# Attention with maxima further ahead, results turned on the chip, and the merge beside the last pair of heads

### Which function is being tuned?

```python
x = layernorm(x + block_sparse_attention(x))     # 4096 tokens, 16 heads of 16, blocks of 64
x = layernorm(x + top2_of_8_gelu_experts(x) + shared_gelu_ffn(x))
x = layernorm(recurrent_mixer_and_squared_relu_ffn(x))   # h = leaky_relu(rms(x) @ Wfc.T); x + scale * (h*h @ Wmlp.T)
x = layernorm(x + silu_experts(x))
# attention, block l of 64 queries: keys of blocks l-1, l, l+1 and of the first and last block;
# the first and the last block of queries see all 4096 keys (softmax over each row)
```

### What was edited?

The maxima of a pair now run 12 steps ahead of its steps (4 before, behind a whole pair of maxima alone), and the band steps of a pair come before its full ones. The maxima row is turned and laid in five pieces. Each result (17 per pair) is copied to `raw`, turned by TensorE, and copied by ScalarE or VectorE into `context`, which lies token by token on the chip; the scratch in DRAM, the `fold` product and `merge_heads` go. Division, addition of the input and the statistics run beside the steps of the last pair; normalising, turning into `xT` and the two stores come behind it.

```diff
     STEPS = FULL + DB
...
+    TOTAL = PAIRS * STEPS
+    LAST = PAIRS - 1
...
-        max_row = m.sb("max_row", [NBLK, P], F32R)
+        max_row = [m.sb(f"max_row{i}", [PB, P], F32R) for i in range(2)]
...
-        raw = [m.sb(f"raw{i}", [P, DB, 2 * BLK]) for i in range(2)]
-        raw_f = [m.sb(f"raw_f{i}", [2 * QG, 2 * BLK]) for i in range(2)]
-        halves = m.sb("halves", [P, 2 * BLK])
-        fold = m.sb("fold", [P, 2 * QG])
+        raw = [m.sb(f"raw{i}", [P, P]) for i in range(2)]
+        context = m.sb("context", [P, TT + 1, H, VW])
...
-            steps = []
-            for n in range(STEPS):
-                kinds = "bbbb" if LEAD <= n < LEAD + FULL else "bcb"
-                taken_now = [(kind, next(bands if kind == "b" else stretches, None)) for kind in kinds]
-                steps.append([u for u in taken_now if u[1] is not None])
+            kinds = ["bbb"] * 4 + ["bbbb"] * 8 + ["bbc"] * 8 + ["bbcc", "ccc", "ccc", ""]
+            steps, known, turned = [], 0, 0
+            for own in kinds:
+                units = []
+                if turned < 4 and known >= min(PB * (turned + 1), NBLK - 2):
+                    units.append(("t", turned))
+                    turned += 1
+                for kind in own:
+                    units.append((kind, next(bands if kind == "b" else stretches)))
+                    known += kind == "b"
+                steps.append(units)
+            steps[-1].append(("t", 4))
...
+        def maxima_of(g):
+            return divmod(g + LEAD, STEPS) if g + LEAD < TOTAL else None
+        def finished(g):
+            if g < 0:
                 return None
-            if i < STEPS - LEAD:
-                return p, i + LEAD
-            return (p + 1, i - (STEPS - LEAD)) if p + 1 < PAIRS else None
-        def steps():
-            for r in range(PAIRS + 1):
-                for i in range(STEPS):
-                    yield r if r < PAIRS else None, r - 1 if r > 0 else None, i
+            e, i = divmod(g, STEPS)
+            return e * OUTS + i if i < DB else e * OUTS + DB if i == STEPS - 1 else None
+        def results(g):
+            return 0 if g < 0 else g // STEPS * OUTS + min(g % STEPS + 1, DB) + (g % STEPS == STEPS - 1)
+        def kept(eng, w):
+            eng.wait_ge(kept_by[w % 2], w // 2 + 1)
+        def tiles_of(n):
+            return slice(2 * n, 2 * n + 2) if n < DB - 1 else slice(ENDS - 1, ENDS) if n == DB - 1 else slice(ENDS, ENDS + 1)
...
+            def results_read(g):
+                if results(g - 1) > 0:
+                    pe.wait_ge(o_out, results(g - 1))
+                for w in range(max(results(g - 2) - 2, 0), results(g - 2)):
+                    kept(pe, w)
...
+            def turn_out(w):
+                if w is None:
+                    return
+                pe.wait_ge(o_out, w + 1)
+                nc.tensor.transpose(o_ps[:, (1 + w % 2) * P:(2 + w % 2) * P], raw[w % 2][:, :], ident[:, :]).then_inc(out_turned, 1)
...
+            for g in range(TOTAL):
+                ms = maxima_of(g)
+                units = len(M[ms[1]]) if ms is not None else 0
+                for at in range(max(units, 3)):
+                    if at < units:
+                        maxima(*ms, at)
+                    if at < 3:
+                        scores(g, at)
+                if g > 0:
+                    results_read(g - 1)
+                    turn_out(finished(g - 2))
+                    values(g - 1)
+            results_read(TOTAL - 1)
+            values(TOTAL - 1)
+            turn_out(finished(TOTAL - 1))
+            for n in range(OUTS):
+                turn_rows(n)
```

ScalarE and VectorE, copies of results and work beside the last pair:

```diff
+            def keep_even(g):
+                w = finished(g - 3)
+                if w is not None and w % 2 == 0:
+                    act.wait_ge(pv_done, g - 1)
+                    act.wait_ge(o_out, results(g - 2))
+                    keep(act, nc.scalar.copy, w)
...
+            for g in range(TOTAL):
+                ms = maxima_of(g)
                 units = range(len(M[ms[1]])) if ms is not None else range(0)
-                for part in units[:1]:
-                    maximum(*ms, part)
-                if p is not None and i == STEPS - LEAD + 1:
-                    take_row(p, e)
-                if done[0] is not None:
-                    out(*done[0])
-                for part in units[1:]:
-                    maximum(*ms, part)
-                done = [done[1], (e, i) if e is not None else None]
-            for last in done:
-                out(*last)
+                for at in units[:1]:
+                    maximum(*ms, at)
+                out(g - 2)
+                w = finished(g - 3)
+                if w is not None and w % 2 == 1:
+                    dve.wait_ge(pv_done, g - 1)
+                    keep(dve, nc.vector.tensor_copy, w)
+                for at in units[1:]:
+                    maximum(*ms, at)
+                if g >= LAST * STEPS:
+                    i = g - LAST * STEPS
+                    for n in range(OUTS):
+                        if INVERT_AT[n] == i:
+                            invert(n)
+                        if MULTIPLY_AT.get(n) == i:
+                            multiply(n)
+                    for n in range(OUTS):
+                        if MEASURE_AT[n] == i:
+                            measure(n)
```

GpSimd, pieces of the row and the sum with the input:

```diff
+            def lay_row(p, h):
+                r = PARTS * p + h
+                pool.wait_ge(m_reduced, p * UNITS + TURN[h] + 1)
+                to = q[p % 2][MROW:MROW + 1, 1 + PB * h:1 + PB * h + blocks_in[h], :] if h < 4 else \
+                    q[p % 2][MROW:MROW + 1, 0:NBLK:NBLK - 1, :]
+                pool.dma_start(to.bitcast(F32), max_row[r % 2][0:blocks_in[h], :].bitcast(F32)).then_inc(row_in[r % 2], 16)
...
+            def join(n):
+                if n == DB:
+                    kept(pool, PAIRS * OUTS - 1)
+                    nc.gpsimd.tensor_tensor(context[:, ENDS, :, :], context[:, ENDS, :, :], context[:, ENDS + 1, :, :], ALU.add
+                                            ).then_inc(ends_joined, 1)
+                pool.wait_ge(hidden_in[n % 2], 16 * (n // 2 + 1) if n < DB else 16 * (n // 2 + 2))
+                for j in range(width(n)):
+                    t = tiles_of(n).start + j
+                    if n < BY_POOL or n == DB:
+                        pool.wait_ge(inverted, n + 1)
+                        if t >= 2:
+                            pool.wait_ge(added, t - 1)
+                        nc.gpsimd.tensor_tensor(*products(n, j), ALU.mult).then_inc(by_pool, 1)
+                        pool.wait_ge(by_pool, (t if n < DB else 2 * BY_POOL) + 1)
+                    else:
+                        pool.wait_ge(by_dve, t - 2 * BY_POOL + 1)
+                    nc.gpsimd.tensor_tensor(rows[:, t, :], scaled[t % 2][:, :], hidden[n % 2][:, j, :], ALU.add).then_inc(added, 1)
```

The rows lie in DRAM in an order shifted by half a tile, so `mix_tokens` loads each group of `part` in three or four pieces. It also fetches, scales and splits the weights of `mix_channels` between its own groups, and these steps are gone from the head of `mix_channels`:

```diff
                 for a, half in enumerate((base, second)):
-                    sp.dma_start(half[g % BS][:, :, :], scratch_rows(part_d[a * T:(a + 1) * T, :], g)).then_inc(base_in[g % BS], 16)
...
+                    pieces = [(high, slice(0, own), of[g][low, 0:own, :]), (low, slice(1, GT), of[g][high, 0:GT - 1, :])]
+                    if g > 0:
+                        pieces.append((low, slice(0, 1), of[g - 1][high, GT - 1:GT, :]))
+                    else:
+                        pieces.append((low, slice(0, 1), of[NGRP - 1][low, GT - 1:GT, :]))
+                    if g == NGRP - 1:
+                        pieces.append((high, slice(GT - 1, GT), of[g][high, GT - 1:GT, :]))
+                    for at, js, piece in pieces:
+                        sp.dma_start(half[g % BS][at, js, :], piece).then_inc(base_in[g % BS], 16)
...
+                if g == 3:
+                    sp.dma_start(mlp_row[:, :], row(mlp_scale).broadcast_to([P, D])).then_inc(later_in, 16)
+                    sp.dma_start(wf, WfcT.rearrange("(k p) n -> p k n", p=P)).then_inc(later_in, 16)
+            sp.wait_ge(later_low, 1)
+            sp.dma_start(wm, WmlpT.rearrange("(k p) n -> p k n", p=P)).then_inc(later_in, 16)
...
+                if g == 3:
+                    pool.wait_ge(later_in, 48)
+                    nc.gpsimd.tensor_tensor(wm, wm, mlp_row[:, :].rearrange("p (a d) -> p a d", a=1).broadcast_to([P, KF, D]),
+                                            ALU.mult).then_inc(wm_ready, 1)
+                if g in (1, 4):
+                    part, of = (wf_part, wf) if g == 1 else (wm_part, wm)
+                    pool.wait_ge(later_high, 1 if g == 1 else 2)
+                    nc.gpsimd.tensor_tensor(part[1][:, :, :], of, part[0][:, :, :].bitcast(F32), ALU.subtract).then_inc(later_low, 1)
...
+                if g == 1:
+                    act.wait_ge(later_in, 32)
+                    nc.scalar.copy(wf_part[0][:, :, :], wf).then_inc(later_high, 1)
+                if g == 4:
+                    act.wait_ge(wm_ready, 1)
+                    nc.scalar.copy(wm_part[0][:, :, :], wm).then_inc(later_high, 1)
```

(152 more changed lines are left out.)

438 lines of the change are left out of this document (194 added, 244 removed).

### What did one profiled run look like?

The page is one execution under the profiler, slowest core; times in us unless marked ns, Lnnn a source line. Parts: engine busy times, 40 slices in busy tenths (PEclk is TensorE's granted clock), DMA queues, the critical chain, the costliest instruction groups (busy, mean ns, idle before and its releaser), DMA issues. The chain is left out here.

```text
span 1976.9 us, 35187 instructions
## 1 busy us (share of the span) xinstructions
PE 1696.3 (86%) x12990; PEld 1392.4 (70%) x12990; DVE 1197.7 (61%) x2634; ACT 879.5 (44%) x1734; POOL 631.1 (32%) x636
## 2 busy tenths in 40 slices
PE   5869999999996568979999859959995399999991
PEld 4667666666664337858888725549994399999991
DVE  4558777777751666746555458756764655656543
ACT  2301666666776135433333246544441044444433
POOL 1340021221023346547777513223330112333111
PEclk9989999999998569999999979979998599999995
DMA  5795233334301781023444331010114113433214
GB/s 183 268 164 78 61 76 74 76 74 90 78 15 23 238 284 48 33 62 67 72 72 73 44 131 64 1 45 22 44 65 162 35 15 109 124 93 90 78 15 171
DMA packets 141798, 173.80 MB, mean 88 GB/s; under 512 B 72298, under 2 KB 108608, under 8 KB 141632
## 3 DMA queue, kind: packets, MB, share of 16 engines
q1 hardware_dynamic: 102400, 116.06, 19.5%
q0 software_dynamic: 32128, 51.82, 12.6%
q10 hardware_dynamic: 7104, 3.67, 1.3%
HBM read 109.20 MB, written 65.54 MB: 88 GB/s over the span
## 5 line engine op out<-in xcount | busy, mean ns | idle before, releaser
L592 DVE TENSOR_REDUCE att_neg_max<-att_m_ps 128x1 f32<-128x320 f32 x496 | 231.9, 486 | 118.9 <-PE att_m_ps L410 108.2
L1763 PE MATMUL silu_h_ps<-silu_xT,silu_w_part 128*128 128x320 f32 x1536 | 236.7, 313 | 0.9 <-DVE silu_xT L1859 0.9
L1763 PEld LDWEIGHTS silu_h_ps<-silu_xT,silu_w_part 128*128 128x128 f32 x1536 | 227.1, 189 | 2.1 <-DVE silu_xT L1859 1.3
L410 PE MATMUL att_m_ps<-att_k,att_q 96*128 96x384 f32 x496 | 209.9, 432 | 8.4 <-DMA att_k<-qk 2.2
L410 PEld LDWEIGHTS att_m_ps<-att_k,att_q 96*128 96x128 f32 x496 | 93.4, 188 | 98.2 <-DVE att_neg_max L592 68.1
L1728 POOL DMA_INDIRECT summed<-silu_y,all_table x40 | 63.3, 1584 | 256.2 <-DVE silu_y L1899 148.5
L1489 POOL DMA_INDIRECT part<-gelu_y,all_table x72 | 118.5, 1646 | 60.1 <-DVE gelu_y L1610 51.9
L557 ACT ACTIVATE att_prob_f<-att_b_ps 128x1024 f32<-128x1024 f32 x64 | 65.5, 1023 | 157.8 <-PE att_b_ps L434 157.8
L1775 PE MATMUL silu_y_ps<-silu_w_part,silu_h_part 128*128 128x256 f32 x960 | 116.5, 283 | 2.2 <-DVE silu_w_part L1875 2.2
L1775 PEld LDWEIGHTS silu_y_ps<-silu_w_part,silu_h_part 128*128 128x128 f32 x960 | 115.9, 192 | 2.5 <-DVE silu_w_part L1875 2.5
L1518 PE MATMUL gelu_h_ps<-gelu_wu_part,gelu_xT 128*128 x402 | 110.1, 409 | 2.6 <-DVE gelu_wu_part L1617 2.5
(11 more groups left out here) (317 smaller groups left out, 4031.1 us busy)
## 6 DMA issues: line engine op xcount, KB each, us to landing
experts_w<-in_dram SPq DMA_DIRECT2D x24, 1024.0 KB, 8.5
qk<-qkv_part POOLq DMA_DIRECT2D x32, 512.0 KB, 3.4
att_k<-qk SPq DMA_DIRECT2D x192, 64.0 KB, 2.3
att_q<-qk SPq DMA_DIRECT2D x168, 64.0 KB, 3.0
v<-qkv_v POOLq DMA_DIRECT2D x8, 544.0 KB, 5.0
att_v<-v SPq DMA_DIRECT2D x8, 544.0 KB, 4.1
qkv_x<-in_dram SPq DMA_DIRECT2D x8, 512.0 KB, 6.3
merge_c<-context SPq DMA_DIRECT2D x8, 512.0 KB, 5.1
```

The costliest lines, as they stand in the source:

```text
L410: nc.tensor.matmul(bank[:, 0:2 * LOCAL].rearrange("p (a n) -> p a n", a=2), q[b][0:MROW, x, :], local_and_global(b, x), start=True, stop=T ...
L592: ins = nc.vector.tensor_reduce(neg_max[p % 2][:, x:x + 1], m_ps[u % 2][:, 0:LOCAL + 2 * BLK], AX.X, ALU.max, negate=True)
L1763: mm = nc.tensor.matmul(h_ps[u % 2][a][:, :], w12_part[f % RING][wp][:, a, k, :], xT[s][xp][:, k, rows], start=(i == 0), stop=(i == 3 * KD ...
```

### How long did it take before?

| what | value |
|---|---|
| median of 3 runs | 1975.4 us (1974.25 to 1977.59) |
| profiled execution's own time | 1978.74 us |
| its span in the trace | 1976.9 us |
| TensorE, VectorE, ScalarE, GpSimd busy | 86%, 61%, 44%, 32% |
| attention, first maxima product | 129.9 us |
| attention, last copy of results | 628.5 us |
| router stage, first instruction | 714.9 us |
| `mix_channels`, first product | 1309.6 us |

### What was expected?

The prediction took TensorE to bound the attention loop (busy 52.09 of 53 us), and nothing the stretch behind it. Its terms, -28 - 49 - 13 + 22 + 8 + 10 + 3 + 3 = -44 us, were rounded to -40: 1935 us, between 1903 and 1966.

### What happened to the run time?

The edit saved 0.9% of the run time.

The changed kernel took 1958.0 us (median of 4 runs, 1955.4 to 1959.4) beside 1975.1 us before: a ratio of 0.991, 95% interval 0.9893 to 0.9927, so 17 us faster. The forecast was 1935 us, 40 us faster.

The account below looks back on a forecast made before the run.

Parts of the forecast that it names:

- Shorter lead-in: Before the attention loop: the lead-in, 56 us for 92 maxima, shrinks to 44 maxima and two turns, -28 us.
- Merging stage gone: Behind the attention loop: the DRAM round trip and merging stage, 87 us, go; a 38 us tail stays, so -49 us.
- 136 turns of results on TensorE: Added on TensorE: 136 turns of results, each with its load, at 0.16 us, 22 us.
- Last pair lengthened only by copies on ScalarE: In the last pair's steps, where ScalarE is busy 26.93 of 28 us: copies of results on ScalarE add 3 us.
- Sixteen more steps with maxima: In the attention loop: sixteen more steps carry maxima, 0.65 us each, adding 10 us.
- 40 turns of maxima rows: Added on TensorE: 40 turns of maxima rows at 0.2 us each, 8 us.
- Mixing stage: In the mixing stage: weight splits and more, smaller loads add 3 us.
- -13 us at its end: Ahead of the second network's products: 17 us become first split, cast, subtraction and handshakes, 4 us in all, so -13 us.
- The strongest way named for the other side: New handshakes stall TensorE 0.6 us in each of 192 steps, 115 us instead of 30: about 2020 us; chance of slower 0.06.

### Why was the prediction right in its direction and wrong in its size?

The kernel before formed the maxima of a whole pair alone, then ran a loop that TensorE bounds, and then merged the heads in a stage of its own. The forecast was a sum of -44 us, rounded to 40 us faster; measured were 17 us (1975.1 to 1958.0, ratio 0.9893 to 0.9927), and 23 us between the two profiled executions, from which the sizes below are taken.

The main cause of the outcome: three stretches in which the attention loop or the next products did not run shrank by 96 us together (lead-in 57.4 to 31.0, merging 86.4 to 30.8, the gap ahead of the second network 17.5 to 3.6), and 76 of them were paid back beside running work: the attention loop grew from 441.2 to 505.8 us and the mixing stage from 149.5 to 160.9. The forecast had 43 us of growth for the loop and 3 for the mixing stage, 30 too few together. The merging work still belongs beside the last pair: with all of it put behind, the same kernel took 1991.4 us, slower than before the change.

- **Shorter lead-in, forecast -28 us: right.** It fell by 26.4 us. With the maxima 20 steps ahead in place of 12 the lead-in was 14 us longer, the loop 4.4 us shorter, and the kernel 9 us slower.
- **Merging stage gone, forecast -49 us with a tail of 38 us: right in kind, and too careful.** The tail behind the loop was 30.8 us, 55.6 us less than the old stage, at 275 GB/s where 250 had been assumed.
- **136 turns of results on TensorE, forecast 0.16 us each, 22 us: right.** Without them the kernel was 21 us faster and the loop 21.5 us shorter. The duration of a turn in the trace, 289 ns, would have given 39 us.
- **Last pair lengthened only by copies on ScalarE, forecast 3 us: this step failed.** The prediction let the divisions, sums and statistics run beside the last pair for nothing. They cost the loop 12.8 us: with them moved behind it the last pair took 52.2 us in place of 64.9. TensorE was busy only 51.0 of these 64.9 us. In the band steps it stood still for copies that waited in VectorE's order, behind an inverse sum that waited for GpSimd. At the end it had finished 7.1 us before VectorE came to the last copy. With seven buffers for the inverse sums in place of four the loop was 5.7 us shorter and the kernel took 1953.1 us. The band steps then took no longer than without merging (40.5 us), but some 4 us went back to a granted clock of 0.50 for 9 us, behind an idle 2.5 us of TensorE.
- **Sixteen more steps with maxima, forecast 0.65 us each, 10 us: too small.** Before the change a pair took 58.2 us with maxima beside it and 38.5 without, 0.82 us for each of 24 steps. The four steps that the seventh pair gained are 3.7 us by the same trace (58.2 against 54.5). The twelve in the last pair are about 11: with all merging behind it that pair took 52.1 us against 38.5 before, of which 2.5 are turns of results. Together that is 15 us.
- **40 turns of maxima rows, forecast 0.2 us each, 8 us: too small, and not fully explained.** Of the loop's 64.6 us there remain 64.6 - 21.5 - 12.8 - 15 = 15 us, some 2 us in each of the first seven pairs. With the turns of results left out an inner pair still took 59.96 us against 58.23 before. Row turns, the copies into `context`, which no term of the sum held inside the first seven pairs, and the new order of band and full steps share this. Moving the row turns one place later took away most of the wait for the product just before (10.0 to 3.0 us of idle time before their loads), and the kernel was 8 us slower, so that wait alone is not the reason. The parts were not told apart.
- **Mixing stage, forecast +3 us against -13 us at its end: the first of these terms was mis-sized too.** The gap at the end shrank by 13.9 us, as said, but the stage grew by 11.4. With the weights loaded, scaled and split where they were before, the stage took 152.3 in place of 160.9 us, and the kernel 8 us more. So 8.6 us belong to the weight work; the other 2.8 may be the loads in pieces. GpSimd's passes of 4.5 us over the weights hold VectorE: a scan of 1.28 us took 3.08 us there, and the scaling of a tile 4.60 in place of 0.82.

The strongest way named for the other side, stalls of 0.6 us in each of 192 steps by the new handshakes, did not come about: an inner pair of 24 steps grew by 4.5 us, 0.19 us for each step.

### What carries over to other kernels?

Work moved beside a bound loop is free only if no engine of the loop waits for it in order. Look at which instruction of VectorE or ScalarE in the loop stands behind one that waits for a slower engine, and give that hand-over more than one step of slack (seven buffers in place of four took 5.7 us off the loop here). Price an instruction added to a busy TensorE by what the loop loses, 0.16 us of a traced 0.29 here, but count every copy and every unit that it adds to a double-buffered chain as well. Where a step type occurs both with and without the work in question, as the pairs with maxima (58.2 us) and without (38.5 us) did before the change, take the price from the difference. A long pass on GpSimd beside VectorE work has to be priced as time of both engines, as the scan of 1.28 us that took 3.08 shows.

### What did the runs show of the hardware?

- Turns of 128x128 fp32 show a duration of 289 ns and cost TensorE about 0.16 us each in this loop. The Trainium skill, page "TensorE: Matmul & The Clock Gate", section "Part 4: PE-mode transpose", gives about 275 ns for the duration of one in a kernel; the trace's 289 ns is near that duration, and the cost is another number.
- A 128x2048 pass of GpSimd over weights lasted 4.5 to 4.6 us. A tile's scaling on VectorE, begun beside one, lasted 4.60 us where the longest without such passes was 0.82 us, and a scan 3.08 us where it took 1.28.
- Behind an idle 2.5 us of TensorE in the loop, the run with seven buffers was granted a clock of 0.50, the lower level (1.2 GHz), for 9 us; the same full steps took 2.14 us in place of 1.24.
- A step of the attention loop can grow by a change of place alone: the same instructions with four row turns one place later took 63.5 us for a pair in place of 62.7.
